# Twenty shared groups a hop with rows fetched by SyncE and ScalarE, and 128 columns in the spread and the last products

## The chip, the cores and the metric

One core of a Trainium2 chip. The time is device microseconds of one execution; the kernel before takes 16066.06 us (median of three). Its engines are TensorE (PE), VectorE (DVE), ScalarE (ACT), GpSimd (POOL) and SyncE (SP), each with an instruction stream of its own; they wait for each other through semaphores.

## The reference

There are 12500 nodes with 64 features (`x`) and 400000 edges sorted by `dst`. The first layer makes three hops; the second gates messages. Cut to what matters:

```
h = maximum(layernorm(x), 0)
for _ in range(3):                                    # the hops
    h = segment_sum(h[src] * edge_weight[:, None], dst, 12500)
x = x + h
h = maximum(layernorm(x), 0)
z = concatenate([h[dst], h[src], edge_attr])          # the conv stage
msg = sigmoid(z @ Wf + bf) * softplus(z @ Ws + bs)
x = x + relu((segment_sum(msg, dst) + h) @ Wm + bm)   # the last products
```

## The kernel before

The edges lie in 3125 tiles of 128, one edge on each partition. Five tiles make a group (`GROUP`), five groups a round (`GROUPS_IN_BODY`), so there are 625 groups a hop. In a hop GpSimd gathers the source rows of a tile (256 bytes each) from `h_table` with one indirect DMA, ScalarE multiplies them by the edge weights into `msg`, TensorE multiplies `msg` with a 0/1 matrix (`pick`, made by VectorE) and so sums the edges of equal `dst`, and VectorE adds the 65x128 sums into `acc` at a rank that it loads into a register.

The order is written out by hand in `hop_order`, which every engine calls with its own work. A hop has `LEAD` = 3 rounds, and then `SHARED` = 10 times a stretch of `STRETCH` = 12 rounds and one shared group. In a shared group GpSimd gathers one tile of the five (`shared_group`, through `idx_shared`); the other four (`BY_SYNC`) SyncE fetches row by row in `fetch_rows`. It loads eight indices (`ROWS_IN_LOAD`) from SBUF into registers (line 388, a TENSOR_LOAD) and issues eight DMAs of one row each (line 394). Such a load with its eight rows is called a chunk. SyncE may be two shared groups ahead, as `shared_rows` has two places. The 615 other groups of a hop are GpSimd's alone.

What links the engines: ScalarE's `scale_round` waits for a gather (`gather_done`), scales it and raises `slot_free`; after a group it copies the indices of the group five later into `idx` and raises `idx_ready`. GpSimd's `gather_group` waits for both (`CREDIT` = 25 tiles), so it can be five groups ahead of ScalarE and no more. The first `EARLY` = 2 rounds of hop 0 come ahead of two small gathers (`at_gathered`), from which VectorE finds `first_rank` and SyncE stores and loads it back before its own rows begin.

At a hop's end 14 batches (`NBATCH`) of 7 windows (`BATCH`) are copied from `acc` by ScalarE and GpSimd (`stage_batch`), transposed by TensorE (`turn_batch`), copied, and multiplied with a 0/1 matrix (`spread_batch`, line 810), which puts sums from ranks back to nodes, 66 columns wide. The same is done after the conv stage. The last stage then transposes 7 node tiles a batch, 64 columns each, which GpSimd copied beforehand (`stage_rows`), and multiplies by `w_out`, whose 65th row is the bias (`last_products`).

Of the kernel before, what the change touches and what calls it, by code (L numbers as in the profile page):

```python
# [18 lines left out]
P = 128  # L19
F32 = mybir.dt.float32  # L20
BF16 = mybir.dt.bfloat16
I32 = mybir.dt.int32
# [8 lines left out]
HOPS = 3  # L31
GROUP = 5
# [5 lines left out]
EARLY = 2  # L38
BY_BANK = 4
SHARED = 10  # L40
LEAD = 3
BY_SYNC = 4
# [5 lines left out]
def build(nc, x, src_t, sync_src, dst_t, dst_rows, w_t, attr_t, w_f, w_s, b_f, b_s, w_m, b_m, out):  # L48
# [9 lines left out]
    assert LEAD + STRETCH * SHARED == POOL_ROUNDS and EARLY < LEAD and SHARED % 2 == 0  # L58
# [23 lines left out]
    with ctx:  # L82
# [26 lines left out]
        idx_shared = sb("idx_shared", [P, 2], I32)  # L109
# [15 lines left out]
        w_out = sb("w_out", [FEAT + 1, FEAT])  # L125
# [15 lines left out]
        rows_out = [batch_of(scratch, 2), batch_of(scratch, 3)]  # L141
        hot = [batch_of(pick[:, :, :, :].rearrange("p q j c -> p (q j c)"), n) for n in range(2)]
# [51 lines left out]
        PER_ROW = 2 * P  # L194
        sync_regs = acc[ROW + 4:ROW + 6, SYNC_AT:SYNC_AT + SHARED * PER_ROW].bitcast(I32)
# [41 lines left out]
        sync_rows = [[sem(f"sync_rows_{n}_{j}") for j in range(BY_SYNC)] for n in range(2)]  # L237
# [14 lines left out]
        residual_done = sem("residual_done")  # L252
# [9 lines left out]
        f_staged = sem("f_staged")  # L262
# [53 lines left out]
        def hop_order(eng, one_round, shared_group):  # L316
# [25 lines left out]
        def _(sp):  # L342
# [8 lines left out]
            sp.dma_start(sync_regs, sync_src).then_inc(sync_loaded, 16)  # L351
# [6 lines left out]
            sp.dma_start(w_out[0:FEAT, :], w_m).then_inc(weights_loaded, 16)  # L358
            sp.dma_start(w_out[FEAT:FEAT + 1, :], b_m).then_inc(weights_loaded, 16)
# [25 lines left out]
            def fetch_rows(k, s):  # L385
                for j in range(BY_SYNC):
                    for c in range(P // ROWS_IN_LOAD):
                        _, nodes = nc.values_load_multi_w_load_instructions(
                            sync_regs[j // 2:j // 2 + 1, bass.ds(k * PER_ROW + (j % 2 * P + c * ROWS_IN_LOAD), ROWS_IN_LOAD)],
                            engines=[SP_ENGINE], min_val=0, max_val=NODES - 1,  # L390
# [61 lines left out]
            with sp.Fori(0, NBATCH // 2 - 1) as b:  # L452
                for s in range(2):
                    store_result(b * 2 + s, s)
# [827 lines left out]
```

## Time and profile before

| what | value |
|---|---|
| median of three executions | 16066.06 us (16064.66 to 16091.98) |
| the profiled execution: own time, span | 16088.93 us, 16087.1 us |
| busy share of the span: PE, DVE, ACT, POOL | 59%, 46%, 34%, 74% |
| the three hops | up to about 11900 us of the span |
| the conv stage | about 12037 to 15950 us |
| spread after it and last products | about 15958 to 16087 us |

Busy shares are means over stages with different limits. Instructions of SyncE, and those with which any engine loads registers or starts DMAs, are not counted as busy; the views show them as SPq or ACTq.

### The profile page before, as it was taken

How to read it: one execution, taken by the hardware profiler on the slowest of the kernel's cores; microseconds unless marked ns; L12 is line 12 of the kernel's file. 1: busy time of each engine (PE TensorE's matmuls, PEld its weight loads, DVE VectorE, ACT ScalarE, POOL GpSimd, SP SyncE). 2: the span in 40 equal slices, each digit the busy share in tenths (PEclk: the TensorE clock that was granted, in tenths of full speed). 3: DMA queues.
4: the chain of work that ended last, by engine and by line, in shares of the span. 5: the costliest groups of instructions: out<-in, count | busy, mean ns of one | idle time of the engine just before them, and what ended most of it. 6: DMA issues, size and time to landing. Idle time of an engine off the chain costs nothing.

```text
span 16087.1 us, 297063 instructions
## 1 busy us (share of the span) xinstructions
PE 9475.7 (59%) x42864; PEld 5572.9 (35%) x42864; DVE 7354.7 (46%) x18759; ACT 5517.3 (34%) x16754; POOL 11833.2 (74%) x12629
## 2 busy tenths in 40 slices
PE   4555555555555555555555555555566677676677
PEld 2222222223222222222322222222246566666666
DVE  4333333333333333333333333333347777777776
ACT  2333333333333333333333333333334444444443
POOL 6777777776777777777677777777747777777775
PEclk5555555555555555555555555555558888888887
DMA  2111111111111111111111111111126666666664
GB/s 59 27 27 27 27 27 27 27 27 30 27 27 27 27 27 27 27 27 27 30 27 27 27 27 27 27 27 27 27 69 175 170 171 170 170 171 170 170 171 119
DMA packets 1095509, 1024.02 MB, mean 64 GB/s; under 512 B 367087, under 2 KB 876175, under 8 KB 1094269
## 3 DMA queue, kind: packets, MB, share of 16 engines
q0 software_dynamic: 396224, 508.91, 16.2%
q1 hardware_dynamic: 698242, 505.22, 11.3%
q10 hardware_dynamic: 416, 4.43, 0.1%
q14 instruction: 587, 4.81, 0.1%
q8 instruction: 40, 0.66, 0.0%
HBM read 983.81 MB, written 33.60 MB: 63 GB/s over the span
## 4 chain that ended last, share of the span: by engine, by line
POOL 65%; issue 24%; DMA 4%; DVE 2%; PE 2%; POOLq 2%; DVEq 0%; ACT 0%; ACTq 0%; SPq 0%
POOL gathered L472 65%; DMA gathered<-src_table,idx 2%; DMA gathered<-h_table,idx 1%; PE psum L810 1%; DVE psum L1181 1%; POOLq L476 1%; POOLq L477 1%; DVE acc L1045 0%; POOLq L321 0%; PE psum L923 0%; POOLq L478 0%; PE psum L881 0%; DVEq L1032 0%; DMA xs<-x 0%; PE psum L834 0%
## 5 line engine op out<-in xcount | busy, mean ns | idle before, releaser
L472 POOL DMA_INDIRECT gathered<-h_table,idx x9225 | 8766.1, 950 | 2914.4 <-issue 2846.0
L787 PE MATMUL psum<-pick,msg 128*65 128x128 f32 x18750 | 6342.9, 444 | 5300.7 <-ACT msg L596 5063.4
L1045 DVE TENSOR_TENSOR acc<-acc,psum 65x128 f32 (+1 forms) x12500 | 3531.1, 282 | 6407.1 <-PE psum L787 5062.9
L596 ACT ACTIVATE msg<-gathered,w 128x64 f32<-128x64 f32 x9225 | 3208.7, 348 | 7872.5 <-DMA gathered<-h_table,idx 7869.2
L787 PEld LDWEIGHTS psum<-pick,msg 128*65 128x65 f32 x18750 | 2778.3, 209 | 8864.9 <-issue 7075.6
L472 POOL DMA_INDIRECT gathered<-src_table,idx x3125 | 2961.4, 948 | 1080.3 <-issue 980.9
L1027 DVE TENSOR_TENSOR pick<-psum,rel 128x640 f32<-128x640 f32 x2500 | 2054.2, 822 | 1323.3 <-issue 1322.0
L879 PE MATMUL psum<-w,scratch 128*128 128x128 bf16 x9375 | 1207.6, 246 | 1187.2 <-DVE msg L1196 1169.7
L881 PE MATMUL psum<-w_edge,attr 128*128 128x128 f32 x6250 | 1648.8, 352 | 0.0
L879 PEld LDWEIGHTS psum<-w,scratch 128*128 128x128 bf16 x9375 | 863.2, 112 | 1400.4 <-DVE msg L1196 1303.4
L881 PEld LDWEIGHTS psum<-w_edge,attr 128*128 128x128 f32 x6250 | 1167.2, 233 | 0.0
L892 PE MATMUL psum<-pick,msg 128*64 128x128 f32 x6250 | 906.1, 297 | 3.3 <-DVE msg L1196 2.4
L704 ACT ACTIVATE psum<-scratch 128x320 f32<-128x320 f32 x625 | 275.7, 441 | 1677.5 <-DVE scratch L1190 1668.3
L892 PEld LDWEIGHTS psum<-pick,msg 128*64 128x64 f32 x6250 | 754.4, 151 | 96.4 <-issue 34.7
L1181 DVE TENSOR_TENSOR psum<-psum,gathered 128x640 f32<-128x640 f32 x625 | 518.6, 830 | 259.3 <-DMA gathered<-src_table,idx 230.0
L709 ACT ACTIVATE scratch<-psum 128x640 f32<-128x640 f32 x625 | 439.5, 703 | 450.2 <-DVE psum L1181 447.6
L714 ACT ACTIVATE scratch<-scratch 128x640 f32<-128x640 f32 x625 | 460.7, 737 | 68.4
L711 ACT ACTIVATE scratch<-scratch 128x640 f32<-128x640 f32 x625 | 460.7, 737 | 20.0
L1188 DVE SCALAR_TENSOR_TENSOR scratch<-psum,scratch 128x320 f32<-128x320 f32 x625 | 307.2, 492 | 344.2 <-issue 341.9
L592 ACT COPY msg<-first_dst 128x5 f32 (+1 forms) x1845 | 360.2, 195 | 133.4 <-issue 117.7
L1196 DVE TENSOR_TENSOR msg<-psum,scratch 128x320 f32<-128x320 f32 x625 | 307.8, 492 | 142.1 <-DVE psum L1181 140.0
L599 ACT COPY idx<-src 128x5 int32 (+1 forms) x1845 | 330.2, 179 | 0.1
(141 smaller groups left out, 2173.7 us busy)
## 6 DMA issues: line engine op xcount, KB each, us to landing
w<-dst_by_rank SPq DMA_DIRECT2D x3125, 96.0 KB
gathered<-h_table SPq DMA_DIRECT2D x15360, 0.2 KB
gathered<-h_table,idx POOLq DMA_INDIRECT x9225
first_dst<-rel_rows SPq DMA_DIRECT2D x625, 160.0 KB
gathered<-src_table,idx POOLq DMA_INDIRECT x3125
attr<-attr_t SPq DMA_DIRECT2D x625, 80.0 KB
h_table<-h SPq DMA_DIRECT2D x42, 224.0 KB
dst_by_rank<-scratch SPq DMA_DIRECT2D x10, 672.0 KB, 3.6
```

Source lines behind the costliest of these rows:

```text
L472: pool.indirect_dma_start(out=out_ap, out_offset=None, in_=table, in_offset=bass.IndirectOffsetOnAxis(ap=index, axis=0)).then_inc(done, 16)
L596: nc.scalar.activation(msg[:, q % SLOTS, j, 0:FEAT], gathered[:, at, 0:FEAT], ACT.Copy, scale=w[:, bass.ds(t + j, 1)]).then_inc(slot_free, 1)
L709: nc.scalar.activation(e, ps_z[s], ACT.Abs).then_inc(act_steps, 1)
L711: nc.scalar.activation(e, e, ACT.Exp, scale=-1.0).then_inc(act_steps, 1)
L714: nc.scalar.activation(lg, e, ACT.Ln, bias=1.0).then_inc(logs_ready, 1)
L787: pe.matmul(ps_sums[slot][0:FEAT + 1, j, :], msg[:, slot, j, :], pick[:, numbers, j, :], start=True, stop=True).then_inc(sums_ready, 1)
L879: pe.matmul(ps_z[s][:, j, :], pick_t[:, s, j, :], q_win[:, s, j, n * F2:(n + 1) * F2], start=(n == 0), stop=False)
L881: mm = pe.matmul(ps_z[s][:, j, :], attr[:, s, j * P:(j + 1) * P], w_edge[:, :], start=False, stop=True)
L892: pe.matmul(conv_sums[s][j][0:FEAT], msg[:, s, j, 0:FEAT], pick[:, o % GROUPS_IN_BODY, j, :], start=True, stop=True).then_inc(sums_ready, 1)
L1027: v.tensor_tensor(pick[:, s, :, :], numbers.unsqueeze(1).to_broadcast([P, GROUP, P]), rel[:, bass.ds(g * GROUP, GROUP)].unsqueeze(2).to_br ...
L1045: v.tensor_tensor(to, to, ps_sum[j][0:height], ALU.add).then_inc(sums_added, 1)
L1181: v.tensor_tensor(ps_z[o % 2], ps_z[o % 2], gathered[:, q * GROUP:(q + 1) * GROUP, :], ALU.add).then_inc(z_ready, 1)
```

## The change

The constants change, and with them the plan of a hop: one round ahead (`LEAD` and `EARLY` are 1), then 20 times a stretch of 6 rounds and one shared group. Of the five tiles of a shared group SyncE now fetches two by rows, ScalarE two by rows with DMAs of its own, and GpSimd gathers one. `fetch_rows` is one chunk now and is called by both. ScalarE has 32 chunks in a stretch, spread over its first 29 groups by `chunks_in`, each behind the copy into `idx`; its rounds are written out and no longer a loop. The rows of a tile count on two semaphores, one for each half of the partitions. `spread_batch` multiplies all 128 columns. The last stage takes two node tiles at once: `w_out` holds the weight twice on its diagonal, TensorE transposes `h` directly in 128 columns, a unit is 14 tiles, and VectorE adds the bias from `b_out`. The diff, cut:

```
-EARLY = 2
+EARLY = 1
 BY_BANK = 4
-SHARED = 10
-LEAD = 3
-BY_SYNC = 4
+SHARED = 20
+LEAD = 1
+BY_SYNC = 2
+BY_ROWS = 4
...
-        idx_shared = sb("idx_shared", [P, 2], I32)
+        idx_shared = sb("idx_shared", [P, 2, GROUP - BY_ROWS], I32)
...
 
...
+        def fetch_rows(eng, engine, k, s, j, c):
+
+            _, nodes = nc.values_load_multi_w_load_instructions(
+                row_regs[j:j + 1, bass.ds(k * P + c * ROWS_IN_LOAD, ROWS_IN_LOAD)], engines=[engine],
+                min_val=0, max_val=NODES - 1,
+                skip_runtime_bounds_check_because="sources are below the number of nodes")
+            for e in range(ROWS_IN_LOAD):
+                p = c * ROWS_IN_LOAD + e
+                eng.dma_start(shared_rows[p:p + 1, s, j, :],
+                              h_table[bass.ds(nodes[e], 1), :]).then_inc(rows_fetched[s][j][p // (P // 2)], 16)
...
+        def hop_order(eng, one_round, shared_group, written_out=False):
...
             def stretch(k, s, last):
                 first = k * STRETCH + LEAD
-                with eng.Fori(0, STRETCH - 1) as i:
-                    one_round(first + i, k, False, False)
-                one_round(first + (STRETCH - 1), k, True, last)
+                if written_out:
+                    for i in range(STRETCH - 1):
+                        one_round(first + i, k, s, i, False, False)
+                else:
+                    with eng.Fori(0, STRETCH - 1) as i:
+                        one_round(first + i, k, s, i, False, False)
+                one_round(first + (STRETCH - 1), k, s, STRETCH - 1, True, last)
                 shared_group(k, s, last)
 
             with eng.Fori(0, SHARED // 2 - 1) as i:
...
@@ -401,7 +409,9 @@
                     for s in range(2):
                         sp.wait_ge(shared_idx_ready, hop * SHARED + i * 2 + (s + 1))
                         sp.sem_inc(sync_passed, 1)
-                        fetch_rows(i * 2 + s, s)
+                        for j in range(BY_SYNC):
+                            for c in range(P // ROWS_IN_LOAD):
+                                fetch_rows(sp, SP_ENGINE, i * 2 + s, s, j, c)
...
-                    gather(shared_rows[:, s, BY_SYNC, :], h_table, idx_shared[:, s:s + 1], shared_gathered[s])
-
-                hop_order(pool, lambda r, k, end, last: gather_round(hop, r, k), shared_group)
+                    for j in range(BY_ROWS, GROUP):
+                        at = j - BY_ROWS
+                        gather(shared_rows[:, s, j, :], h_table, idx_shared[:, s, at:at + 1], shared_gathered[s])
...
                 pool.wait_ge(sums_added, (hop + 1) * TILES + CREDIT)
                 pool.wait_ge(first_loaded, 16)
...
-
-            def stage_rows(n, k, s):
-                pool.wait_ge(f_turned, n + (CREDIT - 1))
-                nc.gpsimd.tensor_copy(stage[s][:, :, 0:FEAT], h[:, bass.ds(n * BATCH, BATCH), :]).then_inc(f_staged, 1)
-
...
 
-            def scale_round(hop, r, k, last):
-
+            LOADS = P // ROWS_IN_LOAD
+            CHUNKS = (BY_ROWS - BY_SYNC) * LOADS
+            chunks_in = [[(BY_SYNC + n // LOADS, n % LOADS) for n in range(CHUNKS)
+                          if n * (STRETCH * GROUPS_IN_BODY - 1) // CHUNKS == at] for at in range(STRETCH * GROUPS_IN_BODY)]
+
+            def scale_round(hop, r, k, s, i, last):
+
+                if i == 0:
+                    act.wait_ge(shared_idx_ready, hop * SHARED + k + 1)
+                    act.sem_inc(act_passed, 1)
                 for q in range(GROUPS_IN_BODY):
                     n = hop * GROUPS + r * GROUPS_IN_BODY + k + q
                     t = r * BODY + q * GROUP
...
                     nc.scalar.copy(idx[:, q * GROUP:(q + 1) * GROUP], src[:, bass.ds(following, GROUP)]).then_inc(idx_ready, 1)
+                    if i is not None:
+                        for row_tile, c in chunks_in[i * GROUPS_IN_BODY + q]:
+                            fetch_rows(act, ACT_ENGINE, k, s, row_tile, c)
 
...
                 nc.scalar.copy(msg[:, SLOTS - 1, :, FEAT], first_dst[:, bass.ds(t, GROUP)])
                 for j in range(GROUP):
-                    if j < BY_SYNC:
-                        act.wait_ge(sync_rows[s][j], hop * (SHARED // 2 * 16 * P) + (k - s) * (8 * P) + 16 * P)
-                    else:
-                        act.wait_ge(shared_gathered[s], hop * (SHARED // 2 * 16) + (k - s) * 8 + 16)
+                    if j < BY_ROWS:
+                        for half in range(2):
+                            act.wait_ge(rows_fetched[s][j][half], hop * (SHARED // 2 * 8 * P) + (k - s) * (4 * P) + 8 * P)
+                    elif j == BY_ROWS:
+                        each = 16 * (GROUP - BY_ROWS)
+                        act.wait_ge(shared_gathered[s], hop * (SHARED // 2 * each) + (k - s) * (each // 2) + each)
                     nc.scalar.activation(msg[:, SLOTS - 1, j, 0:FEAT], shared_rows[:, s, j, :], ACT.Copy,
...
-                nc.scalar.copy(idx_shared[:, s:s + 1], src[:, bass.ds(t + (2 * GROUP + BY_SYNC), 1)]).then_inc(shared_idx_ready, 1)
+                nc.scalar.copy(idx_shared[:, s, :],
+                               src[:, bass.ds(t + (2 * GROUP + BY_ROWS), GROUP - BY_ROWS)]).then_inc(shared_idx_ready, 1)
...
+                act.wait_ge(sync_loaded, 16)
+                act.wait_ge(table_ready, (hop + 1) * (16 * NBATCH))
+                act.sem_inc(act_passed, 1)
                 for r in range(LEAD):
-                    scale_round(hop, r, 0, False)
-                hop_order(act, lambda r, k, end, last: scale_round(hop, r, k, last),
-                          lambda k, s, last: scale_shared(hop, k, s))
...
-            act.wait_ge(residual_done, 1)
-
-            def copy_rows(n, k, s):
-                act.wait_ge(f_turned, n + (CREDIT + 1))
-                nc.scalar.copy(turned[s][0:FEAT, :, :], ps_a[s][0:FEAT, :, :]).then_inc(f_copied, 1)
-
-            batches(act, [copy_rows])
+
+            def copy_rows(u):
+                act.wait_ge(f_turned, u + (CREDIT + 1))
+                if u >= 2:
+                    act.wait_ge(f_done, u - 1)
+                nc.scalar.copy(turned[u % 2], ps_a[u % 2]).then_inc(f_copied, 1)
+
+            for u in range(UNITS):
...
-                    mm = pe.matmul(ps_b[s][:, m, 0:FEAT + 2], spread[s][:, m, :], turned[s][:, m, 0:FEAT + 2], start=True, stop=True)
+                    mm = pe.matmul(ps_b[s][:, m, :], spread[s][:, m, :], turned[s][:, m, :], start=True, stop=True)
...
-                pe.wait_ge(f_staged, n + 1)
-                pe.sem_inc(pe_passed, 1)
+            def turn_rows(u):
+                if u >= 2:
+                    pe.wait_ge(f_copied, u - 1)
                 for m in range(BATCH):
-                    mm = pe.transpose(ps_a[s][0:FEAT, m, :], stage[s][:, m, 0:FEAT], ident[:, :])
+                    k = u * UNIT + 2 * m
+                    mm = pe.transpose(ps_a[u % 2][:, m, :], h[:, k:k + 2, :].rearrange("p t f -> p (t f)"), ident[:, :])
                 mm.then_inc(f_turned, 1)
 
-            def last_products(n, k, s):
-                pe.wait_ge(f_copied, n + 1)
-                pe.wait_ge(f_kept, n + (CREDIT - 1))
+            def last_products(u):
...
+                pe.wait_ge(f_copied, u + 1)
+                pe.wait_ge(f_kept, u + (CREDIT - 1))
                 for m in range(BATCH):
-                    mm = pe.matmul(ps_b[s][:, m, 0:FEAT], turned[s][0:FEAT + 1, m, :], w_out[:, :], start=True, stop=True)
+                    mm = pe.matmul(ps_b[u % 2][:, m, :], turned[u % 2][:, m, :], w_out[:, :], start=True, stop=True)
                 mm.then_inc(f_done, 1)
 
-            batches(pe, [turn_rows, last_products])
+            pe.wait_ge(batch_kept, CREDIT + (HOPS + 1) * NBATCH)
+            for u in range(UNITS + 1):
+                if u < UNITS:
+                    turn_rows(u)
+                if u:
+                    last_products(u - 1)
 
...
-            dve.wait_ge(batch_kept, CREDIT + (HOPS + 1) * NBATCH)
-            step(v.memset(turned[0][FEAT:FEAT + 1, :, :], 1.0))
-            v.memset(turned[1][FEAT:FEAT + 1, :, :], 1.0).then_inc(residual_done, 1)
-
-            def result(n, k, s):
-                dve.wait_ge(f_done, n + 1)
-
-                dve.wait_ge(out_stored[s], (n - s) * 8 + 16 * CREDIT)
-                v.scalar_tensor_tensor(out=rows_out[s][:, :, 0:FEAT], in0=ps_b[s][:, :, 0:FEAT], scalar=0.0,
-                                       in1=xs[:, bass.ds(n * BATCH, BATCH), :],
+
+            def result(u):
+                dve.wait_ge(f_done, u + 1)
+                dve.wait_ge(out_stored[u % 2], u // 2 * 16 + 16 * CREDIT)
+                v.tensor_tensor(results[u % 2], ps_b[u % 2].rearrange("p m (t f) -> p (m t) f", t=2),
+                                b_out[:, :].unsqueeze(1).to_broadcast([P, UNIT, FEAT]), ALU.add).then_inc(f_summed, 1)
+                dve.wait_ge(f_summed, u + 1)
+                v.scalar_tensor_tensor(out=results[u % 2], in0=results[u % 2], scalar=0.0,
+                                       in1=xs[:, u * UNIT:(u + 1) * UNIT, :],
                                        op0=ALU.max, op1=ALU.add).then_inc(f_kept, 1)
 
-            batches(dve, [result])
+            for u in range(UNITS):
+                result(u)
 
```

On ScalarE, inside the loop over stretches: one group of the kernel before and the start of the next. L591 and L592 are the wait and the copy of `first_dst` into `msg`, L596 scales the five tiles, L599 copies the next indices.

```order
L591 ISA
L592 COPY msg<-first_dst 128x5
L596 ACTIVATE msg<-gathered,w 128x64 x5
L599 COPY idx<-src 128x5
L591 ISA
L592 COPY msg<-first_dst 128x5
```

The same engine after the change, from the index copy of one group (L605) over one chunk (L321 loads registers, L327 issues one row) to the first scaled tile of the next group:

```order
L605 COPY idx<-src 128x5
L321 ISA
L321 TENSOR_LOAD acc
L327 ISA
L327 DMA gathered<-h_table 1x64
...
L327 ISA
L327 DMA gathered<-h_table 1x64
L597 ISA
L598 ISA
L598 COPY msg<-first_dst 128x5
L602 REGISTER_ALU
L602 ACTIVATE msg<-gathered,w 128x64
```

So a load and eight row DMAs (the dots stand for six of them) now lie between two groups on ScalarE. On TensorE, the end of the program before: the spread (L810), the transposes (L916) and the last products (L923).

```order
L810 MATMUL psum<-scratch 128x66 x7
L310 REGISTER_ALU
L310 COMPARE_AND_BRANCH
L810 MATMUL psum<-scratch,gathered 128x66 x7
L916 MATMUL psum<-ident,gathered 64x128 x14
L923 MATMUL psum<-w_out,scratch 128x64 x7
```

And after the change, with the same work on L827, L934 and L941:

```order
L827 MATMUL psum<-scratch 128x128 x7
L313 REGISTER_ALU
L313 COMPARE_AND_BRANCH
L827 MATMUL psum<-scratch,gathered 128x128 x7
L934 MATMUL psum<-ident,h 128x128 x14
L941 MATMUL psum<-w_out,scratch 128x128 x7
L934 MATMUL psum<-ident,h 128x128 x7
```

All of these are 128 columns wide now, and the transposes read `h` itself and no copy of it.

## Rows read from the trace of the kernel before

**Rows 1.** The page: the chain by engine, and ScalarE's scaling line in the costliest groups.

```profile
POOL 65%; issue 24%; DMA 4%; DVE 2%; PE 2%; POOLq 2%; DVEq 0%; ACT 0%; ACTq 0%; SPq 0%
...
L596 ACT ACTIVATE msg<-gathered,w 128x64 f32<-128x64 f32 x9225 | 3208.7, 348 | 7872.5 <-DMA gathered<-h_table,idx 7869.2
```

**Rows 2.** GpSimd's timeline, 541 to 552 us (start, length); then all shared gathers.

```profile
541.11 0.95 POOL L472 DMA_INDIRECT gathered<-h_table,idx  x1 [0.30 <-issue]
...
551.14 0.95 POOL L472 DMA_INDIRECT gathered<-h_table,idx  x1 [0.30 <-issue]
...
L472 POOL DMA_INDIRECT gathered<-h_table,idx_shared x30: 940/951/957, 547.4 to 11829.9; - x30
...
DMA to landing us min/median/max: 2.3/2.5/2.7
```

**Rows 3.** SyncE: its timeline; one chunk; lines L388, L394 (ns min/median/max, first/last start).

```profile
300.02 3287.41 SPq L394 DMA_DIRECT2D gathered<-h_table  x4902
...
L388 SPq FUSED_REGOPS  x2: 51/51/51, 1000.2 to 1005.5; - x2
...
L394 SPq FUSED_REGOPS  x8: 37/37/37, 1002.1 to 1005.0; - x8
...
L388 SPq TENSOR_LOAD <-acc x1920: 1828/1837/2082, 152.5 to 11418.2; - x192
...
L394 SPq DMA_DIRECT2D gathered<-h_table x15360: 224/225/333, 154.5 to 11423.1; - x200
```

**Rows 4.** SyncE's timeline at the start of hop 0.

```profile
73.99 0.25 SPq L368 DMA_DIRECT2D base_dram<-acc  x1
...
154.52 5.62 SPq L394 DMA_DIRECT2D gathered<-h_table  x9
```

**Rows 5.** ScalarE's queue by line: loads of three, of seven registers; a one-row DMA; L596.

```profile
L334 ACTq TENSOR_LOAD <-acc x13: 697/704/713, 3957.8 to 4007.0; - x13
...
L334 ACTq TENSOR_LOAD <-acc x13: 974/1364/1404, 11941.6 to 11993.3; - x13
...
L560 ACTq DMA_DIRECT2D acc<-dst_t x1: 235/235/235, 3.0 to 3.0; - x1
...
L596 ACTq FUSED_REGOPS  x635: 46/46/46, 1000.7 to 1997.8; - x159
```

**Rows 6.** ScalarE at a shared group: first, last register instruction; its timeline.

```profile
L605 ACTq FUSED_REGOPS  x1: 131/131/131, 548.8 to 548.8; - x1
...
L614 ACTq FUSED_REGOPS  x1: 46/46/46, 550.0 to 550.0; - x1
...
549.08 0.20 ACT L606 COPY msg<-first_dst 128x5 f32 x1
...
550.62 0.19 ACT L592 COPY msg<-first_dst 128x5 f32 x1
```

**Rows 7.** Windows: length, busy of PE, PEld, DVE, ACT, POOL; clock, DMA.

```profile
11960.00:11980.00 20.00, 20.00 (x165) 17.65 (x163) 12.19 (x40) 9.78 (x39) 0.00 (x0) 1.00 0.32 97
15980.00:16000.00 20.00, 20.00 (x114) 20.00 (x114) 13.50 (x42) 6.76 (x21) 5.68 (x23) 0.50 0.00 0
...
16021.00:16084.10 63.10, 61.52 (x294) 58.26 (x294) 10.34 (x16) 12.57 (x14) 7.78 (x14) 0.50 0.18 48
```

**Rows 8.** TensorE's timeline in these stages; then a VectorE copy of 896 elements.

```profile
11951.66 1.74 PE L834 MATMUL psum<-pick,h 128*64 128x128 f32 x14
...
15983.96 3.20 PE L810 MATMUL psum<-scratch 128*128 128x66 f32 x14
...
15987.70 3.20 PE L810 MATMUL psum<-scratch,gathered 128*128 128x66 f32 x14
...
16027.66 1.70 PE L916 MATMUL psum<-ident,gathered 128*64 128x128 f32 x7
16029.15 3.09 PE L923 MATMUL psum<-w_out,scratch 65*128 65x64 f32 x14
...
L1129 DVE COPY scratch<-psum x14: 1090/1092/1092, 11943.1 to 11998.3; 128x896 f32<-128x896 f32 x14
```

More of the change, by code:

```diff
@@ L141, in build @@
         rows_out = [batch_of(scratch, 2), batch_of(scratch, 3)]
+        UNIT = 2 * BATCH
+        UNITS = NT // UNIT
+        results = [a.rearrange("p m (t f) -> p (m t) f", t=2) for a in rows_out]
         hot = [batch_of(pick[:, :, :, :].rearrange("p q j c -> p (q j c)"), n) for n in range(2)]
@@ L236, in build @@
         shared_gathered = [sem(f"shared_gathered_{n}") for n in range(2)]
-        sync_rows = [[sem(f"sync_rows_{n}_{j}") for j in range(BY_SYNC)] for n in range(2)]
+        rows_fetched = [[[sem(f"rows_fetched_{n}_{j}_{half}") for half in range(2)] for j in range(BY_ROWS)] for n in range(2)]
         sync_loaded = sem("sync_loaded")
@@ L382, in _ @@
                          first_rank_dram.rearrange("(b e) o -> o b e", e=BATCH)).then_inc(first_loaded, 16)
[L385 to L390, printed above, removed]
-                            skip_runtime_bounds_check_because="sources are below the number of nodes")
-                        for e in range(ROWS_IN_LOAD):
-                            p = c * ROWS_IN_LOAD + e
-                            sp.dma_start(shared_rows[p:p + 1, s, j, :], h_table[bass.ds(nodes[e], 1), :]).then_inc(sync_rows[s][j], 16)
             sp.wait_ge(sync_loaded, 16)
@@ L502, in shared_group @@
                     pool.sem_inc(pool_passed, 1)
[L503 to L505 removed]
+                    for j in range(BY_ROWS, GROUP):
+                        at = j - BY_ROWS
+                        gather(shared_rows[:, s, j, :], h_table, idx_shared[:, s, at:at + 1], shared_gathered[s])
+                hop_order(pool, lambda r, k, s, i, end, last: gather_round(hop, r, k), shared_group)
                 pool.wait_ge(sums_added, (hop + 1) * TILES + CREDIT)
@@ L815, in _ @@
                     sum_round(hop, r, 0)
-                hop_order(pe, lambda r, k, end, last: sum_round(hop, r, k), lambda k, s, last: sum_shared(hop, k))
+                hop_order(pe, lambda r, k, s, i, end, last: sum_round(hop, r, k), lambda k, s, last: sum_shared(hop, k))
                 batches(pe, [turn_batch, spread_batch], hop * NBATCH)
@@ L1090, in rest_of_hop @@
                     hop_round(hop, r, 0, False, False)
-                hop_order(dve, lambda r, k, end, last: hop_round(hop, r, k, end, last),
+                hop_order(dve, lambda r, k, s, i, end, last: hop_round(hop, r, k, end, last),
                           lambda k, s, last: hop_shared(hop, k, last))
```

61 lines of the change are left out of this document (28 added, 33 removed).

## The prediction

> **What bounds the kernel now.** I read the page's chain first: 65% of the span is GpSimd's and 24% is issue time, and no other engine has more than 4% [rows 1]. In the list of costliest groups ScalarE's scaling line is idle before its work for 7872.5 us, nearly all of it until a gather has landed [rows 1]. So in the hops ScalarE waits for GpSimd. The timeline shows the pace: from the gather at 541.11 to the eighth after it at 551.14 pass 10.03 us, so 1.255 us each, of which 0.95 us is busy, and this with the shared gather at 547.4 among them [rows 2]. 30 of these, one for each shared group, start between 547.4 and 11829.9 [rows 2].
>
> Then I read the queue of SyncE, for it already does what ScalarE is now to do. From 300.02 on it issues 4902 one-row DMAs in 3287.41 us, 0.671 us each, and 5.36 us for a chunk of eight [rows 3]. Inside a chunk: the register load takes 1.837 us, and the eight rows follow at (1005.0 - 1002.1)/7 = 0.41 us, of which 0.225 us is the DMA instruction itself and the rest two register instructions and the steps between them [rows 3]. The engine that issues stands still for all of that; on SyncE nothing else waited for it.
>
> **The change part by part.**
>
> *Gathers.* Before, GpSimd makes 615 groups of 5 gathers and 10 shared ones, 3085 a hop. After, 605 groups of 5 and 20 shared groups of 1 make 3045 a hop. 120 fewer at 1.255 us: -150.6 us, as long as GpSimd sets the pace. A stretch is now 6 rounds of 25 gathers and a shared one, 151 x 1.255 = 189.5 us. There are 60 stretches.
>
> *SyncE.* 256 rows in a stretch at 0.671 us are 171.8 us, less than 189.5, and it runs up to two shared groups ahead. In hop 0 its first row waits for the chain behind the two small gathers: these now come one round (31 us) earlier, so the start moves from 154.5 [rows 4] to about 123, and the first two tiles are in by 123 + 172 = 295. The first shared gather stood behind 15 rounds at 547.4 [rows 2] and now stands behind seven, 200 gathers or 251 us earlier, at 296: just in time, once. GpSimd asks for at_ready and base_stored one round earlier, at about 106 us; base_dram was issued at 73.99 [rows 4], so it won't wait. I cost SyncE at nothing; what hides it is that margin, and if it were gone each shared group would be late by the difference alone.
>
> *ScalarE: the term that decides.* In each stretch it now also runs 32 chunks of a register load and eight row DMAs, in its own stream, between a group's index copy and the next group's first copy. Behind a chunk on that stream are queued the scaling of the next five tiles, for which TensorE waits, and through slot_free and idx_ready, five groups later, GpSimd. The cost of a chunk is not shown on ScalarE before, so I build it. The register load: ScalarE loads three values in 0.704 us and seven in 1.364 us [rows 5], 0.165 us a value, so eight take 1.53 us; SyncE's own load of the same kind takes 1.837. The one-row DMA that ScalarE issues at the start takes 0.235 us, SyncE's 0.225 [rows 3, 5], and a register instruction 46 ns for 37 [rows 3, 5]. So 5.36 - 0.31 + 8 x 0.02 = 5.2 us. Bounds: below, 1.53 + 0.12 + 8 x 0.41 = 4.93; above, SyncE's load and the same additions, 5.52. Next, what a group costs when its gathers are already there. The shared group shows it, as its rows wait ready: its first register instruction is at 548.8, the one of its last copy at 550.0, and the next group begins 0.1 later, so its issue takes 1.3 us, while the datapath works from 549.08 to 550.62, 1.54 us [rows 6]. The datapath lags behind by half a us, and that lag lies under the row DMAs of a chunk. I take 1.3 us, with 1.05 below (without two instructions like the one of 0.131 us [rows 6], which only a shared group has) and 1.55 above (if nothing overlaps).
>
> Sum for a stretch: 31 groups x 1.3 = 40.3, plus 32 x 5.2 = 166.4, is 206.7 us against GpSimd's 189.5. ScalarE becomes the bound. A slot with one chunk takes 6.5 us where GpSimd needs 6.28 for five gathers, and a slot with two takes 11.7; the credit of five groups (31 us) only delays the moment when GpSimd stalls. So +17.2 x 60 = +1032 us over GpSimd's pace. Bounds: 31 x 1.05 + 32 x 4.93 = 190.3, which is +0.8 x 60 = +48; and 31 x 1.55 + 32 x 5.52 = 224.7, which is +2112.
>
> A rule of the Trainium skill speaks for the change here. DMA: Bandwidth & Descriptors, section Issuing engines are not separate DMA queues, says that issuing from several engines saves only the time in which a sequencer starts a DMA, and that this is usually small beside the DMA itself; the table of its section Anatomy of one DMA — SWDGE (gpsimd) path puts the dispatch at some 50 ns. With 50 ns for the DMA instruction, a chunk would be an estimated 5.2 - 8 x 0.185 = 3.7 us, a stretch 159 us, and GpSimd would stay the bound. The rows show 0.225 and 0.235 us, and what counts here is the time of the issuer, so I go by the rows.
>
> *Written-out rounds.* ScalarE's loop body grows fourfold. SyncE runs a body as long already, and the stalls this costs are inside its 0.671 us, so I add nothing.
>
> *Spreading over 128 columns.* 42 batches at the hop ends and 14 at the end of the conv stage. Now a batch has 14 matmul passes of 66 columns in 3.20 us; batches follow at 3.74 us (15983.96 to 15987.70) [rows 8], and TensorE is busy for 20.00 of 20.00 us at a granted clock of 0.50 [rows 7, 8]. The stage that multiplies 128 columns, at 11960 to 11980, is as full, at a clock of 1.00, and does 14 passes in 1.74 us [rows 7, 8]. If the clock rises to its upper level (2.4 GHz), TensorE needs half of 3.74, 1.9 us, for a batch, and VectorE, busy for 13.50 of the same 20 us [rows 7], 2.5 us a batch; with waits between engines I put a batch at 2.8: -0.94 x 56 = -53 us. If it stays at 1.2 GHz, 14 passes at twice 1.74 us are 0.28 us more than 3.20: +16. Transposes stay 65 wide, and TensorE's pauses grow as it gets faster, so I take the middle, -20.
>
> *Last products in pairs.* This stage takes 63.1 us, TensorE busy for 61.52 of them [rows 7], with 7 transposes in 1.70 us and 14 product passes in 3.09 for each of 14 batches [rows 8]. Now there are seven units, each of as many instructions, 128 wide: at the lower clock 7 x 21 passes x 2 x 0.124 = 36 us, plus some 3 to fill and drain: -24. At the upper clock VectorE's two passes over 896 elements (1.09 us for one such copy [rows 8]) would set about 2.5 a unit, 23 us in all: -40. I take -32. VectorE's new bias add lies under TensorE's work but for the last unit, which the 3 us hold.
>
> Sum: 16088.9 (the profiled execution's own time, 23 us above the median of 16066.1) - 150.6 + 1032 - 20 - 32 = 16918 us.
>
> **The rivals.**
>
> *A: ScalarE keeps up, GpSimd stays the bound, and the kernel is faster.* The place is the chunk on ScalarE. The sign turns where the excess eats what the rest saves: 202.6/60 = 3.4 us a stretch, at 192.9 us; with groups of 1.3 us that is a chunk of 4.77, with groups of 1.05 one of 5.01. For it: my lower bounds give 190.3, and groups could be cheaper still where activations are drained under the DMAs. Against it: the load and the DMA instruction are measured on ScalarE itself. Time: 16088.9 - 202.6 = 15886 with no excess, up to 15934 at the lower bounds. Chance 0.15. The Trainium skill's page named above would have it so too.
>
> *B: ScalarE's issue costs more than SyncE's,* as a DMA or a register load waits until the activations ahead are drained, or as two engines issue at once. For it: nothing shows the two issuing side by side. Against it: at the hop end a register load on ScalarE keeps 0.704 us with copies ahead of it [rows 5]. Time: at the upper bounds 15886 + 2112 = 17998. Chance 0.11.
>
> *C: rows come late.* The last chunk is in the 29th of 30 slots, so the shared group follows one group later, 1.3 us after the last row was issued. GpSimd's shared gathers land a median of 2.5 us after their issue [rows 2]; if a row takes as long, a wait of some 1 us in each of 60 stretches is possible: +60 on top of my forecast. It changes no sign and is within its range.
>
> **How the numbers follow.** The forecast, ScalarE the bound at 196 to 218 us a stretch, has 0.70 (16280 to 17600); A 0.15, B 0.11, and 0.04 remain for a near tie. Predicted is the likeliest, 16918. The range goes from 16100 to 17600: it leaves out A and the upper part of B. Within 0.2% (32 us, about what a measurement of this kernel can tell from no change) I see 0.03, faster 0.16, slower 0.81.
>
> **What the profile after would show.** Right: the idle time before the gather line grows to some 1000 us more, released by ScalarE; shared gathers 207 us apart; ScalarE's loads near 1.55 us and its row DMAs near 0.23; the chain through ScalarE's queue. In the spread stage a clock of 1.00 and batches closer than 3.74 us. Wrong: gathers still at 1.255 us without gaps, or row DMAs on ScalarE well under 0.2 us, or groups that cost under 1 us between chunks.

## The result, and the profile after

| | before | after |
|---|---|---|
| median, on one chip | 16078.08 us (4 runs, 16064.66 to 16091.98) | 16780.17 us (4 runs, 16773.36 to 16781.52) |
| ratio after/before | | 1.0435 [1.042, 1.045] |
| the profiled execution: own time, span | 16088.93 us, 16087.1 us | 16781.52 us, 16779.4 us |

The kernel is 4.35% slower. The forecast was 16918 us, slower; the time lies inside its range, 138 us under the number. First the page of the kernel after: the span, busy shares, the queue that holds the program's instructions, the chain by engine and by line, and three of the costliest groups (busy us, mean ns | idle us before them, and what ended it).

```profile
span 16779.4 us, 345001 instructions
PE 7429.4 (44%) x42717; PEld 6372.3 (38%) x42717; DVE 7332.2 (44%) x18758; ACT 4723.9 (28%) x16747; POOL 11719.9 (70%) x12495
q14 instruction: 1590, 13.03, 0.3%
ACTq 38%; issue 33%; POOL 8%; ACT 7%; DVE 6%; PE 2%; DVEq 2%; DMA 2%; POOLq 0%; SPq 0%
ACTq L327 30%; POOL gathered L475 8%; ACTq L321 6%; ACT msg L602 5%; DVE acc L1069 2%; DVE psum L1205 2%; DMA gathered<-src_table,idx 1%; DVEq L1056 1%; ACTq L602 1%; ACT idx L605 1%; ACT msg L598 1%; PE psum L804 1%; ACTq L597 1%; DVE scratch L1214 1%; DVE scratch L1179 1%
L475 POOL DMA_INDIRECT gathered<-h_table,idx x9075 | 8623.6, 950 | 3752.6 <-issue 2755.8
L598 ACT COPY msg<-first_dst 128x5 f32 (+1 forms) x1815 | 361.4, 199 | 9452.8 <-issue 9378.0
L602 ACT ACTIVATE msg<-gathered,w 128x64 f32<-128x64 f32 x9075 | 2372.4, 336 | 96.9 <-DMA gathered<-h_table,idx 90.1
```

The chain was GpSimd's for 65% [rows 1]; now GpSimd has 8%, and ScalarE's queue (ACTq), which before had 0%, has 38%: 30% is L327, the row DMAs, and 6% L321, the register loads. ScalarE's datapath is busy for only 28% of the span, so the busy share hides the bound. The scaling line waited 7872.5 us for gathers [rows 1] and now waits 96.9. The idle time has moved to L598, the first instruction behind each chunk, 9452.8 us, put down to "issue": the datapath waits for its own instruction stream, which is occupied with DMAs. The waits show who else pays (who waited and for whom: us, times, longest); the last row is SyncE's queue.

```profile
ACT msg L598 <- issue: 9378.0, 1743, 10.8
PE psum L804 <- ACT msg L602: 7730.5, 1772, 10.7
POOL gathered L475 <- ACT idx L605: 603.7, 325, 6.3
POOL gathered L475 <- ACT msg L602: 301.4, 57, 5.8
SPq L411 <- ACT idx_shared L625: 1400.4, 43, 34.7
```

GpSimd waits for ScalarE for 603.7 + 301.4 = 905 us. SyncE, with its own 256 rows a stretch, has time to spare: 1400.4 us. ScalarE's timeline shows the slots (start, length), and the last row is GpSimd's, from the same stretch of time.

```profile
1000.49 3.16 ACTq L327 DMA_DIRECT2D gathered<-h_table  x8
1004.14 0.20 ACT L598 COPY msg<-first_dst 128x5 f32 x1 [5.06 <-issue]
1004.26 1.30 ACT L602 ACTIVATE msg<-gathered,w 128x64 f32<-128x64 f32 x5
1005.47 0.18 ACT L605 COPY idx<-src 128x5 int32 x1
1007.06 3.24 ACTq L327 DMA_DIRECT2D gathered<-h_table  x8
1010.52 0.20 ACT L598 COPY msg<-first_dst 128x5 f32 x1 [4.87 <-issue]
...
1022.29 0.20 ACT L598 COPY msg<-first_dst 128x5 f32 x1 [10.28 <-issue]
...
1024.78 0.95 POOL L475 DMA_INDIRECT gathered<-h_table,idx  x1 [5.34 <-ACT idx L605]
```

From one L598 to the next are 1010.52 - 1004.14 = 6.38 us for a group with one chunk, where GpSimd needs 6.28 for five gathers; a slot with two chunks, which follows here, takes 1022.29 - 1010.52 = 11.8 us, and behind it GpSimd stands for 5.34 us until ScalarE has copied its indices (L605). Next ScalarE's lines, each of ns min/median/max and first to last start. First all loads and rows, then those of SyncE. Then the index copies at shared groups: those in the looped part of hop 0, and those in its last two stretches. Last the shared gathers.

```profile
L321 ACTq TENSOR_LOAD <-acc x1920: 1784/1948/2125, 118.6 to 12563.4; - x192
L327 ACTq DMA_DIRECT2D gathered<-h_table x15360: 228/229/557, 120.7 to 12568.7; - x200
L327 ACTq FUSED_REGOPS  x15360: 37/37/43, 120.6 to 12568.6; - x200
L321 SPq TENSOR_LOAD <-acc x1920: 1828/1837/2072, 119.3 to 12370.7; - x192
L327 SPq DMA_DIRECT2D gathered<-h_table x15360: 224/225/332, 121.4 to 12375.6; - x200
...
L625 ACT COPY idx_shared<-src x16: 173/175/177, 531.6 to 3632.6; 128x1 int32 x16
...
L625 ACT COPY idx_shared<-src x3: 175/175/175, 3838.2 to 4205.2; 128x1 int32<-128x1 int32 x2, 128x1 int32 x1
...
L475 POOL DMA_INDIRECT gathered<-h_table,idx_shared x60: 940/952/957, 298.0 to 12561.2; - x60
```

The looped stretches are (3632.6 - 531.6)/15 = 206.7 us apart, against a forecast of 206.7. The last two are (4205.2 - 3838.2)/2 = 183.5 us apart. A hop has 18 of the first kind and 2 of the second, since `hop_order` runs its loop over pairs for `SHARED // 2 - 1` turns and writes the last pair out with fixed numbers. The first shared gather starts at 298.0; 296 was forecast.

From GpSimd's first gather in a hop to its last pass 4129.0, 4113.8 and 4110.8 us, where it was 3881.5, 3884.1 and 3849.6: +738.4 us for the three. The last stage, from its first transpose to the end of the span, went from 65.3 us to 29.3: -36. Together that is +702, and the profiled executions' own times differ by +692.6. The -10 between them have three parts, read from GpSimd's gathers and TensorE's first transpose. From the last gather of the conv stage to that transpose, where the spread lies, it is 57.3 us for 71.9, -14.6. From the last gather of a hop to the first behind it, the three together are 6.1 us shorter. And the conv stage itself, first to last gather, is 10.7 us longer (3956.6 for 3945.9), which this record doesn't explain. The windows of these stages (length; busy us of PE, PEld, DVE, ACT, POOL; clock, DMA share), and TensorE's timeline: L827 is the spread, L934 and L941 the transposes and last products.

```profile
4210.00:4266.00 56.00, 38.16 (x294) 36.20 (x294) 28.17 (x100) 25.03 (x84) 15.13 (x56) 0.82 0.24 55
16712.00:16749.00 37.00, 31.62 (x278) 29.97 (x279) 31.98 (x105) 14.21 (x46) 11.45 (x45) 0.95 0.00 1
16750.00:16779.40 29.40, 18.19 (x147) 17.29 (x147) 15.30 (x15) 6.24 (x7) 0.00 (x0) 0.84 0.42 109
...
16724.46 1.82 PE L827 MATMUL psum<-scratch 128*128 128x128 f32 x14 [0.69 <-DVE scratch L1076]
16729.73 1.82 PE L827 MATMUL psum<-scratch 128*128 128x128 f32 x14 [0.69 <-DVE scratch L1076]
...
16756.13 0.93 PE L934 MATMUL psum<-ident,h 128*128 128x128 f32 x7
16756.90 1.73 PE L941 MATMUL psum<-w_out,scratch 128*128 128x128 f32 x14
16758.46 0.93 PE L934 MATMUL psum<-ident,h 128*128 128x128 f32 x7
```

In the spread after the conv stage the clock is at 0.95 of full speed (the upper level, 2.4 GHz, nearly throughout), where it stood at 0.50 (1.2 GHz) with TensorE busy for all of the window [rows 7]. 14 passes of 128 columns take 1.82 us, where 14 of 66 took 3.20 [rows 8], and two batches follow in 16729.73 - 16724.46 = 5.27 us, 2.64 each, for 3.74 before. VectorE is busy for 31.98 of 37 us, and TensorE waits for it for 0.69 us in every second batch: it paces this stage now. The last stage takes 29.4 us, with units 16758.46 - 16756.13 = 2.33 us apart.

### The profile page after: what moved, and what is told of

Its sections match the earlier page's. It is cut to its first block, busy times and chain, and to the rows that moved or that the text cites. A ratio compares the mean times of both kernels' runs of the same rounds, so it can differ in the third digit from the quotient of the medians.

```text
span 16779.4 us, 345001 instructions
## 1 busy us (share of the span) xinstructions
PE 7429.4 (44%) x42717; PEld 6372.3 (38%) x42717; DVE 7332.2 (44%) x18758; ACT 4723.9 (28%) x16747; POOL 11719.9 (70%) x12495
## 3 DMA queue, kind: packets, MB, share of 16 engines
q1 hardware_dynamic: 698356, 505.28, 10.7%
q14 instruction: 1590, 13.03, 0.3%
## 4 chain that ended last, share of the span: by engine, by line
ACTq 38%; issue 33%; POOL 8%; ACT 7%; DVE 6%; PE 2%; DVEq 2%; DMA 2%; POOLq 0%; SPq 0%
ACTq L327 30%; POOL gathered L475 8%; ACTq L321 6%; ACT msg L602 5%; DVE acc L1069 2%; DVE psum L1205 2%; DMA gathered<-src_table,idx 1%; DVEq L1056 1%; ACTq L602 1%; ACT idx L605 1%; ACT msg L598 1%; PE psum L804 1%; ACTq L597 1%; DVE scratch L1214 1%; DVE scratch L1179 1%
## 5 line engine op out<-in xcount | busy, mean ns | idle before, releaser
L475 POOL DMA_INDIRECT gathered<-h_table,idx x9075 | 8623.6, 950 | 3752.6 <-issue 2755.8
L804 PE MATMUL psum<-pick,msg 128*65 128x128 f32 x18750 | 4419.9, 420 | 7981.0 <-ACT msg L602 7730.5
L804 PEld LDWEIGHTS psum<-pick,msg 128*65 128x65 f32 x18750 | 3702.7, 225 | 8697.7 <-DVE pick L1051 6062.2
L598 ACT COPY msg<-first_dst 128x5 f32 (+1 forms) x1815 | 361.4, 199 | 9452.8 <-issue 9378.0
L602 ACT ACTIVATE msg<-gathered,w 128x64 f32<-128x64 f32 x9075 | 2372.4, 336 | 96.9 <-DMA gathered<-h_table,idx 90.1
L909 PE MATMUL psum<-pick,msg 128*64 128x128 f32 x6250 | 868.7, 289 | 4.1 <-DVE msg L1220 2.6
L909 PEld LDWEIGHTS psum<-pick,msg 128*64 128x64 f32 x6250 | 716.9, 145 | 94.3 <-issue 30.1
L605 ACT COPY idx<-src 128x5 int32 (+1 forms) x1815 | 325.3, 179 | 0.0
```

The source lines that it names most:

```text
L475: pool.indirect_dma_start(out=out_ap, out_offset=None, in_=table, in_offset=bass.IndirectOffsetOnAxis(ap=index, axis=0)).then_inc(done, 16)
L598: nc.scalar.copy(msg[:, q % SLOTS, :, FEAT], first_dst[:, bass.ds(t, GROUP)])
L602: nc.scalar.activation(msg[:, q % SLOTS, j, 0:FEAT], gathered[:, at, 0:FEAT], ACT.Copy, scale=w[:, bass.ds(t + j, 1)]).then_inc(slot_free, 1)
L804: pe.matmul(ps_sums[slot][0:FEAT + 1, j, :], msg[:, slot, j, :], pick[:, numbers, j, :], start=True, stop=True).then_inc(sums_ready, 1)
L909: pe.matmul(conv_sums[s][j][0:FEAT], msg[:, s, j, 0:FEAT], pick[:, o % GROUPS_IN_BODY, j, :], start=True, stop=True).then_inc(sums_ready, 1)
```

## The experiments

My theory after the result: ScalarE's own instruction stream makes the stretch as long as it is, 32 chunks plus 31 groups' issue; and the stretches that are written out with fixed numbers are shorter because their groups cost less to issue. The rival: 512 one-row DMAs a stretch, from two queues and beside the gathers, hold each other or GpSimd's gathers up. Ratios below are each to the kernel before on the same chip, run beside them: 16125.56 us (7 runs) for the first four, 16088.89 (9 runs) for the last four.

**1. All of ScalarE's stretches written out.** Same rows, same chunks; only the numbers in ScalarE's instructions are fixed within a hop.

```
+            if written_out:
+                for k in range(SHARED):
+                    stretch(k, k % 2, k == SHARED - 1)
+                return
             with eng.Fori(0, SHARED // 2 - 1) as i:
```

> The changed kernel, but ScalarE's whole hop is written out: all 20 stretches with fixed numbers instead of a loop over stretches. The row DMAs, their number and their order are the same. Theory 1 (ScalarE's issue time sets the stretch): the two stretches of a hop that are already written out take 183.5 us instead of 206.6, since a group there costs 0.3 us of issue and not 1.1, so every stretch falls under GpSimd's 189.5 and the time is 16780 - 3 x (4118 - 3821) = 15890 us. Theory 2 (the row DMAs of two engines and the gathers hold each other up on the DMA side): the rows are the same, so the time stays near 16780.

Measured 15906.34 us, ratio 0.987 [0.9853, 0.9886]. The page of this kernel, and the index copies at its shared groups in hop 0:

```profile
q14 instruction: 1448, 11.86, 0.2%
POOL 29%; issue 25%; ACTq 24%; ACT 9%; DVE 6%; DMA 3%; PE 2%; DVEq 2%; POOLq 1%; SPq 0%
L479 POOL DMA_INDIRECT gathered<-h_table,idx x9075 | 8625.7, 950 | 2863.3 <-issue 2716.1
...
L629 ACT COPY idx_shared<-src x17: 173/175/176, 678.2 to 3713.8; 128x1 int32<-128x1 int32 x17
```

Stretches are (3713.8 - 678.2)/16 = 189.7 us apart, which is GpSimd's pace of 151 gathers, 1.256 us each as before the change. GpSimd's idle time before its gathers is 889 us less than in the changed kernel (2863.3 for 3752.6). All 30720 row DMAs are still there, so the rival falls with this run: the same rows, from two queues and beside the gathers, leave the stretch at GpSimd's pace. Why a group is cheaper to issue, the two forms show side by side. In the looped code of the changed kernel, the register instruction ahead of a group's first copy, those between its scalings, and the one ahead of its next load; then the first place and the load in its written-out stretches:

```profile
L597 ACTq FUSED_REGOPS  x1: 51/51/51, 1010.3 to 1010.3; - x1
L602 ACTq FUSED_REGOPS  x4: 46/46/46, 1010.7 to 1011.0; - x4
L321 ACTq FUSED_REGOPS  x1: 46/46/46, 1011.2 to 1011.2; - x1
...
L597 ACTq FUSED_REGOPS  x1: 51/51/51, 3905.9 to 3905.9; - x1
L321 ACTq TENSOR_LOAD <-acc x1: 1946/1946/1946, 3906.3 to 3906.3; - x1
```

0.9 us in the first form, with nine register instructions in the group, among them those ahead of the scalings; 0.4 in the second, where two are left and none lies between the scalings. In both forms the load starts while scalings still run (the second form's last copy ends at 3907.5, its load started at 3906.3): the stream goes ahead and they drain under it. What the written-out group saves is the register instructions.

**2. Three of ScalarE's 32 chunks moved to SyncE.**

```
+MORE_BY_SYNC = 3
...
+                        for c in range(MORE_BY_SYNC):
+                            fetch_rows(sp, SP_ENGINE, i * 2 + s, s, BY_SYNC, c)
...
-            CHUNKS = (BY_ROWS - BY_SYNC) * LOADS
+            CHUNKS = (BY_ROWS - BY_SYNC) * LOADS - MORE_BY_SYNC
```

> The changed kernel with 3 of ScalarE's 32 chunks in a stretch moved to SyncE (35 and 29). The number of rows is the same. Theory 1: ScalarE needs 31 x 1.13 + 29 x 5.38 = 191 us a stretch and SyncE 35 x 5.36 = 188, GpSimd 189.5, so about 191 us a stretch and 15935 us. Theory 2: the rows are the same, so near 16780.

Measured 15918.73 us, ratio 0.9877 [0.986, 0.9893]. The index copies at shared groups in hop 0:

```profile
L628 ACT COPY idx_shared<-src x17: 173/175/176, 501.3 to 3545.8; 128x1 int32 x17
```

Stretches of (3545.8 - 501.3)/16 = 190.3 us in the looped part. Three chunks fewer, 3 x 5.38 = 16.1 us, take the looped stretch from 206.7 to 190.6 of ScalarE's own time: the stretch follows ScalarE's sum, nearly the whole excess is gone, and both engines are nearly level. The rows are the same in number and place, only the issuer of three chunks differs: again the stream and not the transfers.

**3. ScalarE fetches one tile, GpSimd two.**

```
-BY_ROWS = 4
+BY_ROWS = 3
```

> The changed kernel with one tile of a shared group on ScalarE instead of two; GpSimd gathers two. Theory 1: ScalarE needs 31 x 1.13 + 16 x 5.38 = 121 us a stretch, so GpSimd is the bound with 3065 gathers a hop at 1.255 us, 3847 us, and the time is 16780 - 3 x (4118 - 3847) = 15966 us. Theory 2: half of the rows that were added are left, so about half of the slowdown, some 16400 us.

Measured 15975.76 us, ratio 0.9913 [0.9896, 0.9929]. The chain by engine:

```profile
POOL 63%; issue 24%; DVE 5%; DMA 2%; POOLq 2%; DVEq 2%; PE 1%; ACT 0%; ACTq 0%; SPq 0%
```

With 16 chunks ScalarE's queue is out of the chain (0%), GpSimd is the bound as in the kernel before, and it pays 60 more gathers. Cost on ScalarE counts only from the point at which its sum passes GpSimd's.

**4. No chunk on ScalarE.** Its two tiles are not fetched, and the shared group scales what lies there.

```
-            for e in range(ROWS_IN_LOAD):
+            for e in range(ROWS_IN_LOAD if engine == SP_ENGINE else 0):
...
+                    if BY_SYNC <= j < BY_ROWS:
+                        pass
```

> The changed kernel with ScalarE's 32 register loads a stretch but none of its row DMAs; its two tiles of each shared group are not fetched and are scaled as they lie. Theory 1: ScalarE needs 31 x 1.13 + 32 x 2.1 = 102 us a stretch, GpSimd is the bound, 15890 us; the load itself keeps 1.95 us, so it isn't lengthened by the row DMAs ahead of it. If the loads take 1.53 us here, the row DMAs ahead of a load had made it longer. Theory 2 expects 15890 too.

A single run: 15911.92 us. The loads were meant to stay, but the trace has no load of L321 on ScalarE at all, it seems because nothing uses the registers any more. So this is the kernel with no chunk, and it doesn't tell what a load costs without rows. What it tells is the floor: with nothing fetched on ScalarE, the time is that of experiment 1 (15906.34). There, ScalarE's 15360 rows cost nothing that can be seen.

**5. The wide spread alone, in the kernel before.**

```
-                    mm = pe.matmul(ps_b[s][:, m, 0:FEAT + 2], spread[s][:, m, :], turned[s][:, m, 0:FEAT + 2], start=True, stop=True)
+                    mm = pe.matmul(ps_b[s][:, m, :], spread[s][:, m, :], turned[s][:, m, :], start=True, stop=True)
```

> The kernel before with one line changed: the spread multiplies all 128 columns. The theory that the wider passes raise TensorE's clock there: batches at 2.64 us as in the changed kernel and not 3.74, so 1.1 x 56 = 62 us less, some 0.35%. The rival that the clock stays at 1.2 GHz here: 16 us more.

Measured 16021.53 us (5 runs), ratio 0.9963 [0.9949, 0.9977]: -60 us by the ratio (0.0037 x 16089), and -67 between the medians. The window of a hop end, in the kernel before and in this one; then the last stage, from its first transpose to the end of the span, in both; and a batch of last products in this one:

```profile
3952.50:4018.00 65.50, 56.36 (x301) 54.26 (x299) 29.44 (x108) 24.55 (x83) 14.31 (x56) 0.53 0.20 46
3952.50:4018.00 65.50, 36.30 (x304) 33.61 (x302) 37.98 (x109) 26.32 (x90) 18.67 (x60) 0.84 0.23 52
...
16021.80:16087.10 65.30, 61.52 (x294) 58.25 (x294) 9.57 (x16) 12.57 (x14) 7.10 (x13) 0.50 0.19 49
15981.50:16018.20 36.70, 32.35 (x294) 31.96 (x294) 9.60 (x16) 12.48 (x14) 7.13 (x13) 0.97 0.34 88
...
15997.50 1.67 PE L923 MATMUL psum<-w_out,scratch 65*128 65x64 f32 x14
```

At the hop end TensorE is busy for 36.30 us at a mean clock of 0.84, where it was busy for 56.36 at 0.53, for about as many matmuls, of which those of the spread are twice as wide. So more columns made the engine faster, by its clock.

The last stage shows more. Nothing in it was changed, its products are as narrow as before, and yet it takes 36.7 us for 65.3: it comes right behind the spread, and its clock is 0.97 where it was 0.50. 14 of its passes take 1.67 us for 3.09 [rows 8]. Of the 69 us between the two profiled executions 29 lie here, 14 in the spread after the conv stage, and 28 in GpSimd's pauses behind the three hops (10.3, 10.7 and 7.0 us shorter). My sum beforehand, 1.1 us for each of 56 batches of the spread, came near the total by luck: it left the last stage out and counted more at the hops than came.

**6 and 7. Sixteen, and four, rows behind one register load.** These price the load. As many rows, half and twice as many loads.

```
-ROWS_IN_LOAD = 8
+ROWS_IN_LOAD = 16
```

> The changed kernel with 16 indices in a register load instead of 8 (half as many loads on SyncE and ScalarE, the same rows). It tells what in ScalarE's 1.95 us load goes with the values. If 0.165 us a value, as between the loads of three and seven values: 3.27 us a load, a stretch of 31 x 1.13 + 16 x 9.8 = 191.5 us, and some 15970 us. If all of it goes with the values (0.24 us each): 3.9 us, 202 us a stretch, some 16510 us. If a load costs the same whatever it holds: 170 us a stretch on ScalarE, GpSimd is the bound, some 15900 us.

```
-ROWS_IN_LOAD = 8
+ROWS_IN_LOAD = 4
```

> The changed kernel with 4 indices in a register load. ScalarE then has 64 chunks of four rows a stretch. At 0.165 us a value a load takes 1.29 us and a stretch 31 x 1.13 + 64 x 3.2 = 239 us, some 18600 us; at 0.24 us a value 0.98 us, 219 us, some 17450 us. It also doubles the number of places where ScalarE turns from row DMAs to scaling, and leaves the rows as they are, so the theory that the rows hold up each other expects no change from 16780.

Measured 16299.11 us, ratio 1.0123 [1.0103, 1.0143], with 16; and in a single run 17982.67 us with 4. ScalarE's loads, and its index copies at shared groups in hop 0, with 16 and then with 4:

```profile
L321 ACTq TENSOR_LOAD <-acc x960: 3487/3657/3690, 118.1 to 12083.1; - x192
...
L625 ACT COPY idx_shared<-src x17: 173/175/178, 512.8 to 3678.0; 128x1 int32 x17
```

```profile
L321 ACTq TENSOR_LOAD <-acc x3840: 925/1112/1363, 118.2 to 13764.1; - x192
...
L625 ACT COPY idx_shared<-src x15: 173/175/176, 571.0 to 3740.5; 128x1 int32 x15
```

Loads of 4, 8 and 16 values take 1.11, 1.95 and 3.66 us: 0.21 us a value and 0.26 besides, between the two prices (0.165 and 0.24) that my sums beforehand tried. The Trainium skill's page Runtime: NRT & Kernel Launch, section Instruction fetch mechanics, gives some 200 ns a register even in bulk, for loads from HBM; the loads here read SBUF, and these three runs come to much the same, 0.21 us. Twice the rows behind a load save only that 0.26 and the slow first DMA behind it (0.46 us where the others take 0.23), some 9 us a stretch. Stretches are (3678.0 - 512.8)/16 = 197.8 us with 16 and (3740.5 - 571.0)/14 = 226.4 with 4. Whole chunks measure 10.21, 5.38 and 3.00 us for 16, 8 and 4 rows; taking 16, 32 and 64 of them off the stretches of 197.8, 206.7 and 226.4 leaves 34.4, 34.5 and 34.4 us for the 31 groups, 1.11 us each. (By the same sum a written-out stretch of 183.5 us leaves 11.3, 0.37 us a group.) Three sizes with one remainder: the sum "chunks plus issue of the groups" is the right form.

**8. Experiments 1 and 6 together.**

> ScalarE's hop written out as in the run e1_written, and 16 indices in a load. GpSimd set the pace there already (189.6 us a stretch against some 185 on ScalarE), so no more than 0.2% below that run's 15906 us is expected, though ScalarE and SyncE are less busy.

Measured 15874.64 us, ratio 0.9871 [0.9856, 0.9886]. The index copies at its shared groups in hop 0:

```profile
L629 ACT COPY idx_shared<-src x17: 173/175/177, 678.6 to 3713.0; 128x1 int32<-128x1 int32 x17
```

Stretches of (3713.0 - 678.6)/16 = 189.7 us as in experiment 1: once GpSimd is the bound, cheaper chunks bring nothing that this measurement can separate (0.9871 and 0.987). Either version beats both kernels: 0.987 is 1.3% under the kernel before, and 0.987/1.0435 = 0.946 is 5.4% under the changed one.

## Why the prediction came out as it did

**Direction and mechanism: right.** ScalarE became the bound by its instruction stream. Experiments 1 and 2 take the slowdown away with all rows still fetched.

**The looped stretch: right in sum, by two errors that cancel.** Forecast 206.7, measured 206.7. But the chunk was put at 5.2 us and measured 5.38, as the register load takes 1.95 us and not the 1.53 that I drew from loads of three and seven values [rows 5]; those loads (0.165 us a value) are not a measure for this one (0.21). And the group was put at 1.3 us and measured 1.11 to 1.12, as the shared group from which I took it [rows 6] has dearer register instructions (131, 108 and 108 ns, where those of a looped group take 35 to 51). +0.18 x 32 = +5.8 and -0.19 x 31 = -5.9: that the sum met the measurement to 0.1 us was luck.

**The step that failed: "+17.2 x 60 = +1032".** I multiplied the looped stretch by all 60. The kernel's text shows that the last two of each hop lie outside the loop with fixed numbers, and there a group's issue costs about a third. They took 183.5 us, less than GpSimd's 189.6: 6 x (206.7 - 183.5) = 139 us, nearly all of the excess's own miss (887 for 1032) and as much as the 138 us of the whole forecast; what else was off comes to a few us in sum, with the conv stage's +10.7 in it, for which I had no term. Worked out: the excess is 54 x 17.1 - 6 x 6.1 = 887 us, and -150.6 + 887 = 736 against 738.4 measured. That fixed numbers are cheaper is shown by experiment 1. *Written-out rounds*, which I costed at nothing, was the same oversight from the other side: I thought of their instruction traffic only (4.81 MB before, 13.03 after, 11.86 in experiment 1, the fastest of these three), and not of what they save.

**The price of issuing.** The DMA instruction took 0.229 us on ScalarE at the median, 0.225 on SyncE, and 0.385 us from row to row with its two register instructions. 32 chunks of 5.38 us are 172 of the 206.7 us. Here the issuer's time is the cost, and the transfers show none. The rule of the Trainium skill that I had weighed against the rows (DMA: Bandwidth & Descriptors, section Issuing engines are not separate DMA queues), that this time is usually small beside the DMA, would have had ScalarE keep up; here the issue time set the pace.

**Gathers: right**, 9075 + 60 against 9225 + 30, at a pace of 1.256 us in experiment 1. **SyncE: right**, it waits for 1400.4 us. **Rival A** would have come true with three chunks fewer (experiment 2). **Rival B**: the load and the first row behind it are dearer on ScalarE than on SyncE (1.95 for 1.84 us, 0.46 for 0.26), and the chunk, 5.38, stays under the upper bound of 5.52. But nothing waits for scalings to drain: a load that starts among them takes 1.949 us (at 1011.3), one with none near it 1.968 (at 1016.7). And two queues side by side cost the row DMA nothing: 225 ns on SyncE before and after. **Rival C** (late rows) left no trace: in the changed kernel ScalarE's datapath was never idle before the scalings of a shared group, and experiment 1 with the same distance holds GpSimd's pace.

**Spread: -20 met by chance, the clock misjudged.** I took -20 between -53 and +16. The clock rose to its upper level: in the changed kernel a batch behind the conv stage takes 2.64 us, and 2.58 in experiment 5 (2.8 was put down for that case). I held back because the transposes stay 65 wide; that didn't matter. The sum of -20 still came near, for another reason: about -15 is seen behind the conv stage, and only some -6 at the three hop ends, where GpSimd's pause from its last gather to the next hop's first is 71.6 and 68.1 us for 73.4 and 73.4 before. In experiment 5 it is 63.2 and 62.7. My reading is that ScalarE, behind at a hop's end, eats the rest. No run tested that alone, but the other runs speak for it: the pauses are 64.6 and 63.9 us in experiment 1, where ScalarE keeps up, and 93.0 and 92.6 with four rows to a load, where it is furthest behind.

**Last products: the number right, its cause mostly not the one I gave.** -36 for -32 (-24 to -40), and the clock was at 0.84. I had put it down to taking the tiles in pairs, with the clock adding to that only in the upper case. Experiment 5 shows that the wider spread alone, with the last products as narrow as they were, takes this stage from 65.3 to 36.7 us, as the clock stays up. Beside that the pairs bring only the 7 us from there to 29.3. The pairs were not run alone, so what they would save at the lower clock is not known.

**Left open.** Why register loads of other lines are cheaper a value than those of the row indices. What a load of eight costs on ScalarE without rows behind it (experiment 4 turned out not to hold one). Why the mean granted clock was 0.665 with 16 rows to a load (experiment 6) for 0.600 in the changed kernel; it moved no stretch, as ScalarE's chunks account for these. And why the conv stage is 10.7 us longer in the changed kernel, and 6 to 19 us in every experiment that starts from it, where in experiment 5 it is 1.3.

## What to carry to other kernels

A DMA costs its issuer time in its instruction stream, here 0.385 us a row plus 0.21 us for each index that it loads, and 0.67 us a row with all that a chunk of eight has besides; an engine with a low busy share may have no room for it. Add up the stream (DMAs, register loads, register arithmetic, groups) and compare it with the pace of the engine that bounds; here the excess was paid in full, and below that point nothing was (experiments 1, 3 and 4). Count separately what lies inside a loop and what is written out, since fixed numbers issued a group in about a third of the time. And when a change raises TensorE's clock in one stage, look at the stage behind it: it can gain as much, with nothing changed in it.

## What was not expected

Widening the spread's matmuls from 66 to 128 columns made the kernel before faster by 0.37% (0.9963): 14 passes went from 3.20 to 1.82 us, as the granted clock, 0.50 in the spread before [rows 7], went up to its upper level. Before the rise TensorE had been busy in all 20.00 of 20.00 us with 66 columns a pass at the lower level [rows 7], so a full timeline was no sign of a high clock. Nearly half of the gain lay in the last stage, whose narrow products were left alone and ran at a clock of 0.97 behind the wide spread. And a program whose instruction queue moves 11.86 MB instead of 4.81 (experiment 1 and before) kept GpSimd's pace in its hops.
